# Attention stage of a gated cross-attention block, rewritten as one row of 128 two-tile steps

## The diff under test

The attention stage of all 16 batches is written out as one row of 128 steps `g` of two tiles each (8 steps `m` per batch), without hardware loops. Two energy tiles share a PSUM tensor of two banks, and one row maximum, one bias, one reciprocal and one scale serve both. The weights of skip are rescaled per batch (`wsk`), and V with them, so that skip and V products accumulate in one bank, with one addition to x instead of two. ScalarE makes `u32` (bias and scale of an activation) in place of VectorE, three steps ahead of its use. x has three buffers instead of two. The stores of x1 are whole quarters and are issued by ScalarE. The loads of the LoRA operands are issued three batches before the end, those of W and the bias one batch before. G and V of the next batch are made in steps 3 to 6. The FFN stage is as before.

```diff
-            xb = sb("xb", [P, 2, CT, N], F32)
+            xb = sb("xb", [P, 3, CT, N], F32)
-            LAG = 7
-            GV = {9: 0, 10: 1, 11: 2, 12: 3}
+            STEPS = TPB // 2
+            NG = STEPS * B
+            LAG = 3
+            def ahead(g):
+                n = g + 3
+                return divmod(n, STEPS) if 0 <= n < NG else (None, None)
...
                 @block.sync
+                    for g in range(NG + LAG + 2):
+                        b, m = divmod(g, STEPS)
+                        if 1 <= g <= NG:
+                            turn_p(g - 1)
+                        if m in (1, 2, 4, 6) and b + 2 < B:
+                            q = (1, 2, 4, 6).index(m)
+                            if b > 0:
+                                sp.wait_ge(s_x1_stored[q], 16 * b)
+                            load_x(b + 2, q)
+                        if m == 3 and b + 2 < B:
+                            load_ctx(b + 2)
+                        if g == STEPS * (B - 4) + 7:
+                            load_lora()
+                        if g == STEPS * (B - 2) + 7:
+                            sp.wait_ge(s_lora_in, 16 * (1 + 2 * NADAPT))
+                            load_ffn()
...
                 @block.scalar
+                    def u_make(b, i):
+                        q, ct = divmod(i, CT)
+                        cols = slice(q * CH, (q + 1) * CH)
+                        if i == 0:
+                            act.wait_ge(s_nmr, b + 1)
+                        if 8 * b + i >= 2:
+                            act.wait_ge(s_ul, 8 * b + i - 1)
+                        nc.scalar.activation(u32[:, ct, :], xb[:, b % 3, ct, cols], ACT.Identity,
+                                             bias=nmr[:, b % 2, ct:ct + 1], scale=rstd[:, b % 2, ct:ct + 1]
+                                             ).then_inc(s_u32, 1)
+                        if b > 0:
+                            act.wait_ge(s_att, 8 * (b - 1) + 2 * q + 2)
+                        act.wait_ge(s_u32, 8 * b + i + 1)
+                        nc.scalar.activation(uh[:, ct, cols], u32[:, ct, :], ACT.Copy).then_inc(s_uh, 1)
+                    def store_x1(quarter):
+                        b, q = divmod(quarter, NQ)
+                        cols = slice(q * CH, (q + 1) * CH)
+                        act.wait_ge(s_x1, CT * quarter + CT)
+                        act.dma_start(x1_rows[b, :, :, cols], xb[:, b % 3, :, cols]).then_inc(s_x1_stored[q], 16)
...
+                    for g in range(NG + LAG + 3):
+                        b, m = divmod(g, STEPS)
+                        if g >= 7 and g % 2 == 1:
+                            store_x1((g - 7) // 2)
+                        if g >= NG:
+                            continue
+                        exp_tile(g, 0)
+                        exp_tile(g, 1)
+                        to, i = ahead(g)
+                        if to is not None:
+                            u_make(to, i)
+                        if b + 1 < B:
+                            if m == 2:
+                                ctx_high(b + 1)
+                            if m >= 4:
+                                gv_high(b + 1, m - 4)
+                        p_high(g, 0)
+                        p_high(g, 1)
+                        if m in (1, 3):
+                            scan(2 * b + m // 2)
...
                 @block.vector
+                    def row_max(g):
+                        i = 2 * (g % 2)
+                        dve.wait_ge(s_energy, g + 1)
+                        nc.vector.tensor_reduce(nmax[:, i:i + 2], ps_e[g % 2][:, :, :], AX.X, ALU.max,
                                                 negate=True).then_inc(s_nmax, 1)
+                    def add_piece(n):
+                        b, i = divmod(n, STEPS)
+                        q, ct = divmod(i, CT)
+                        x1 = xb[:, b % 3, ct, q * CH:(q + 1) * CH]
+                        dve.wait_ge(s_att, n + 1)
+                        nc.vector.scalar_tensor_tensor(out=x1, in0=ps_s[ct][:, :], scalar=a_sum[:, b % 2:b % 2 + 1],
+                                                       in1=x1, op0=ALU.mult, op1=ALU.add).then_inc(s_x1, 1)
...
+                    for g in range(NG + LAG + 1):
+                        b, m = divmod(g, STEPS)
+                        to, i = ahead(g)
+                        if g < NG:
+                            row_max(g)
+                            row_bias(g)
+                        if 1 <= g <= NG:
+                            p_low(g - 1, 0)
+                            p_low(g - 1, 1)
+                        if g >= LAG + 1:
+                            add_piece(g - LAG - 1)
+                        if g < NG:
+                            row_sum(g)
+                        n = g + 11
+                        if n < NG + STEPS and n // STEPS < B:
+                            stats_of(n // STEPS, n % STEPS)
+                        if g < NG:
+                            row_scale(g)
+                        if b + 1 < B:
+                            if m == 0:
+                                ctx_absmax(b + 1)
+                            if m == 1:
+                                ctx_scale(b + 1)
+                            if m == 2:
+                                ctx_low(b + 1)
+                            if m == 3:
+                                sum_scale(b + 1)
+                            if m == 4:
+                                aggregate(b + 1)
+                            if m == 5:
+                                shift(b + 1)
+                            if m >= 5:
+                                gv_low(b + 1, m - 5)
+                        if 0 < b < B and m == 0:
+                            gv_low(b, 3)
+                        if b == B - 1:
...
+                            if 2 <= m <= 5:
+                                bt_quarter(m - 2)
...
                 @block.tensor
+                    def energy(g):
+                        b, m = divmod(g, STEPS)
+                        if m % 2 == 0:
+                            pe.wait_ge(s_ul, 8 * b + m + 2)
+                        if m == 0:
                             pe.wait_ge(s_gv, 4 * b + 2)
+                        if g >= 2:
+                            pe.wait_ge(s_exp, 2 * (g - 2) + 2)
+                        for t in range(2):
+                            rows = slice((2 * m + t) * P, (2 * m + t + 1) * P)
+                            split_product(ps_e[g % 2][:, t, :],
+                                          [((uh[:, k, rows], ul[:, k, rows]), (gh[:, b % 2, k, :], gl[:, b % 2, k, :]))
+                                           for k in range(CT)], True, True, s_energy if t else None)
+                    def sum_piece(n):
+                        b, i = divmod(n, STEPS)
+                        q, ct = divmod(i, CT)
...
+                        if n >= 2:
+                            pe.wait_ge(s_x1, n - 1)
+                        if i == 0:
+                            pe.wait_ge(s_wsk, b + 1)
+                        split_product(ps_s[ct][:, :],
+                                      [((wsk[:, b % 2, 0, t, rows], wsk[:, b % 2, 1, t, rows]),
+                                        (uh[:, t, cols], ul[:, t, cols])) for t in range(CT)], True, False, None)
                         if ct == 0:
+                            for k in range(2):
+                                pe.wait_ge(s_pt[k], 16 * (4 * b + q + 1))
+                            if i == 0:
                                 pe.wait_ge(s_gv, 4 * b + 4)
+                        split_product(ps_s[ct][:, :],
+                                      [((vh[:, b % 2, m, rows], vl[:, b % 2, m, rows]),
+                                        (pt[:, q % 2, :, m, :], pt[:, q % 2, :, MT + m, :])) for m in range(MT)],
+                                      False, True, s_att)
+
+                    for g in range(NG + LAG):
+                        b, m = divmod(g, STEPS)
+                        if g < NG:
+                            energy(g)
+                        if b + 1 < B and 3 <= m <= 6:
+                            pe.wait_ge(s_gv, 4 * (b + 1) + (m - 3) - 1)
+                            g_or_v(b + 1, m - 3)
+                        if b == B - 1 and m < 4:
+                            pe.wait_ge(s_gv, 4 * B + m - 1)
+                            transpose_lora_b(m)
+                        if g >= LAG:
+                            sum_piece(g - LAG)
```

More of the change, by code:

```diff
@@ L41 @@
 GV_EXP = -7
+V_EXP = -3
 W_EXP = 14
@@ L171, in flamingo_kernel @@
             rstd = sb("rstd", [P, 2, CT], F32)
-            mean = sb("mean", [P, 2, CT], F32)
-            ps_e = [ps("ps_e0"), ps("ps_e1")]
+            nmr = sb("nmr", [P, 2, CT], F32)
+            w_nat = pf
+            ps_e = [phase.enter_context(nc.psum_tensor(f"ps_e{i}", [P, 2, CH], F32)) for i in range(2)]
+            ps_s = [ps("ps_s0"), ps("ps_s1")]
             ps_g = [ps("ps_g0"), ps("ps_g1")]
```

(205 more changed lines are left out.)

413 lines of the change are left out of this document (159 added, 254 removed).

## What the kernel has to compute

```python
def xattn(up, down, Wq, Wk, Wv, Wskip):          # up = layernorm(x) over the last axis
    q, k, v = Wq @ up, Wk @ down, Wv @ down       # per batch
    energy = einsum('bcn,bcm->bnm', q, k) / sqrt(256)
    att = softmax(energy, axis=-1)                # 2048 x 512 per batch
    return Wskip @ up + einsum('bnm,bcm->bcn', att, v)

def ffn(x, lora_A, lora_B, W, bias, lora_weights):
    h = einsum('bsd,nrd->nbsr', x, lora_A)
    lora_out = einsum('nbsr,nor->bso', h, lora_B * 2.0 * lora_weights)
    return x @ W.T + bias + lora_out

x = x + tanh(g_xattn) * xattn(layernorm(x), ctx, Wq, Wk, Wv, Wskip)
x = x + tanh(g_ffn) * ffn(layernorm(x), lora_A, lora_B, W, bias, lora_weights)
```

## The kernel as it stood

| | |
|---|---|
| time, median of 3 runs | 2511.92 us (2509.67 to 2511.99) |
| the profiled execution's own time | 2510.19 us |
| its span in the profile | 2508.4 us |
| PE busy (share of span), instructions | 2376.8 us (95%), 10976 |
| DVE | 1323.5 us (53%), 2731 |
| ACT | 651.0 us (26%), 1237 |
| POOL | 335.8 us (13%), 250 |
| PE <- POOL ul, waits in the first 1170 us | 57.3 us in 14 waits |
| PE <- ACT pf | 44.8 us in 21 waits, the longest 18.9 us |

### Profiler output for the unedited kernel

The page is one execution under the profiler, slowest core; times in us unless marked ns, Lnnn a source line. Parts: engine busy times, 40 slices in busy tenths (PEclk is TensorE's granted clock), DMA queues, the critical chain, the costliest instruction groups (busy, mean ns, idle before and its releaser), DMA issues.

```text
span 2508.4 us, 30788 instructions
## 1 busy us (share of the span) xinstructions
PE 2376.8 (95%) x10976; PEld 1093.3 (44%) x10976; DVE 1323.5 (53%) x2731; ACT 651.0 (26%) x1237; POOL 335.8 (13%) x250
## 2 busy tenths in 40 slices
PE   5999999899999999699999999999999999999999
PEld 2444444444444444355444444444444444444444
DVE  6888888888888888657232323232323232323230
ACT  3555555455555455334000000000000000000000
POOL 1111111111111111101010101010101010101010
PEclk8999999999999999899999999999999999999999
DMA  4677666666666666855222213131313131313120
GB/s 126 151 160 160 153 154 156 151 150 149 153 149 153 146 154 153 198 185 172 63 92 60 96 56 97 53 98 52 100 50 100 50 100 50 100 50 100 57 61 34
DMA packets 372224, 281.99 MB, mean 112 GB/s; under 512 B 296752, under 2 KB 297776, under 8 KB 363824
## 3 DMA queue, kind: packets, MB, share of 16 engines
q1 hardware_dynamic: 367536, 264.31, 40.6%
q10 hardware_dynamic: 4608, 16.78, 2.1%
HBM read 113.25 MB, written 67.11 MB: 72 GB/s over the span
## 4 chain that ended last, share of the span: by engine, by line
PE 55%; DVE 0%; SPq 0%; DMA 0%; ACT 0%; issue 0%; POOL 0%
PE ps_f L1162 18%; PE ps_f L1164 18%; PE ps_f L1163 18%; PE ps_w L1141 2%; PE ps_w L1138 1%; SPq L951 0%; DVE stats L1037 0%; DVE wl L1087 0%; DMA u<-u2t 0%; DVE u L1055 0%; DVE u2t L1067 0%; DVE xring L1081 0%; DVE u2t L1072 0%; ACT wh L1009 0%; ACT u2t L1016 0%
## 5 line engine op out<-in xcount | busy, mean ns | idle before, releaser
L1162 PE MATMUL ps_f<-wh,u2t 128*128 128x512 f16 x2048 | 776.2, 379 | 1.8 <-DVE u2t L1072 1.8
L1163 PE MATMUL ps_f<-wl,u2t 128*128 128x512 f16 x2048 | 776.2, 379 | 0.0
L1164 PE MATMUL ps_f<-wh,u2t 128*128 128x512 f16 x2048 | 776.2, 379 | 0.0
L1081 DVE SCALAR_TENSOR_TENSOR xring<-ps_f,a_ffn,xring 128x512 f32<-128x512 f32 x128 | 96.0, 750 | 665.6 <-PE ps_f L1164 664.7
L1016 ACT ACTIVATE u2t<-u 128x512 f16<-128x512 f32 x128 | 70.3, 618 | 1196.5 <-DMA u<-u2t 1196.5
L450 ACT ACTIVATE pf<-ps_e,nbias,e_scale 128x512 f32<-128x512 f32 x256 | 198.9, 777 | 422.5 <-DVE nbias L588 422.5
L1162 PEld LDWEIGHTS ps_f<-wh,u2t 128*128 128x128 f16 x2048 | 200.4, 98 | 244.1 <-issue 2.6
L1164 PEld LDWEIGHTS ps_f<-wh,u2t 128*128 128x128 f16 x2048 | 200.4, 98 | 241.6
L1163 PEld LDWEIGHTS ps_f<-wl,u2t 128*128 128x128 f16 x2048 | 200.4, 98 | 241.5
L764 PE MATMUL ps_a<-pt,vh 128*128 128x512 f16 x1024 | 305.1, 380 | 0.0
L764 PE MATMUL ps_e<-gh,uh 128*128 128x512 f16 x512 | 201.1, 393 | 103.7 <-POOL ul L376 57.3
(11 more groups left out here) (114 smaller groups left out, 2183.4 us busy)
## 6 DMA issues: line engine op xcount, KB each, us to landing
xb<-in_x SPq DMA_DIRECT2D x64, 512.0 KB, 4.8
x_scratch<-xb SPq DMA_DIRECT2D x128, 256.0 KB, 3.5
xring<-x_scratch SPq DMA_DIRECT2D x32, 1024.0 KB, 5.4
u<-u2t SPq DMA_DIRECT2D x512, 64.0 KB, 2.0
out<-xring SPq DMA_DIRECT2D x31, 1024.0 KB, 3.9
wscan<-in_L_ffn_W ACTq DMA_DIRECT2D x32, 512.0 KB, 4.1
xring<-in_L_ffn_W SPq DMA_DIRECT2D x12, 1024.0 KB, 5.0
ctxr<-in_ctx SPq DMA_DIRECT2D x16, 512.0 KB, 4.8
```

Source lines behind the costliest of these rows:

```text
L1081: nc.vector.scalar_tensor_tensor(out=o, in0=ps_f[oc][:, :], scalar=a_ffn[:, 0:1], in1=o, op0=ALU.mult, op1=ALU.add).then_inc(s_out, 1)
L1162: nc.tensor.matmul(ps_f[oc][:, :], hi, wh[:, n, :], start=kt == 0, stop=False)
L1163: nc.tensor.matmul(ps_f[oc][:, :], hi, wl[:, n, :], start=False, stop=False)
L1164: ins = nc.tensor.matmul(ps_f[oc][:, :], lo, wh[:, n, :], start=False, stop=kt == KT - 1)
```

## Measured

Slower: a run takes 5.5% more time than it did.

| | before | after |
|---|---|---|
| time, median | 2511.95 us (4 runs) | 2650.99 us (4 runs, 2647.95 to 2651.87) |
| span of the profiled execution | 2508.4 us | 2649.0 us |
| TensorE busy in the span | 2376.8 us (95%) | 2411.3 us (91%) |
| VectorE busy | 1323.5 us | 1127.4 us |
| ScalarE busy | 651.0 us | 740.7 us |

The change made the kernel slower: 2651 us against 2512, a ratio of 1.0553 with a 95% interval of 1.0535 to 1.0571. All of it is in the attention stage: the FFN stage takes 1417 us of the span in both. TensorE does the same 10976 instructions as before, and VectorE does 196 us less.

A forecast was written before the change was run, and what follows sets the result against it. TensorE was taken to bound the attention stage; 57.0 + 1.5 + 2 x 5.3 + 2 x 1.9 = 72.9 us a batch against 64.6, so 120 us for 15 batches plus some 5: 2635 us, range 2585 to 2685.

The forecast's parts named there:

- The bound: Attention stage: TensorE is the bound but not saturated, with 57.0 us of matmuls in a batch of 64.6 us.
- What the change removes: Batch start: the wait for ul, 3.7 to 4.6 us, should go; VectorE's saving alone pays nothing.
- The two new waits: Steps 5 and 6: TensorE's products k=2 and k=3 wait for VectorE's late residuals, 5.3 us each.
- The clock: Behind each new wait of a batch, granted clock is lost as behind the old one, 1.9 us each.
- The sum: Attention batch: 72.9 us against 64.6; taken as 8 us more for 15 batches, 120 us, some 5 for the last.
- the other side: Attention stage: new waits hidden or short, ul wait and clock loss gone; batch 59 us, time 2425 us; faster 0.1.

## Afterwards

### Why the prediction was right

The forecast was 2635 us (2585 to 2685) with 0.87 on slower; 2651 us was measured. The main cause is a placement: TensorE's products k=2 and k=3 for the next batch stand directly behind the energy of steps 5 and 6. Each needs a PSUM bank that VectorE frees, by making a residual of G, only at the end of the same step, after its work on that same energy. With nothing changed but those residuals (and the same step for the lora_b pieces) moved to the front of VectorE's step, the kernel took 2431.6 us instead of 2651.0. The kernel before, with only these residuals (and the lora_b pieces) made late in the same way, took 2644.8 us instead of 2511.5.

**The bound.** Said: TensorE, with 57.0 us of matmuls in a batch of 64.6 us. Right. With the two waits gone a batch took 58.6 us, and from 200 to 790 us TensorE's waits for the context's residual (9.4 us) and for the turned P (2.8 us) were all that was left.

**What the change removes.** Said: the wait for ul, the residual of the normalised x, at the batch start goes, since the normalised x is made three steps ahead; VectorE's saving alone pays nothing. Right but for the place. The wait stands in the middle of a batch, not at its start: the first product for G follows it by one tile (tile 9), so it is in front of tile 8, where the third quarter of the normalised x is first needed.

```profile
646.34 0.38 PE L764 MATMUL ps_g<-ctxh,wth 128*128 128x512 f16 x1
```

The distance from one such wait (640.76 us) to the next is a batch all the same, so the 64.6 us hold. From 200 to 960 us the wait for ul went from 46.7 us in 11 waits to nothing. VectorE's busy time fell by 196 us, while the kernel became 139 us slower. The change with the residuals made early is 80 us faster than before (2431.6 against 2511.5). That TensorE no longer waits for ul, nor loses clock behind it, is read from the traces; no run put that wait back by itself.

**The two new waits.** Said: 5.3 us each. Measured: 4.95 and 4.88 us. Their end is the end of the residual to 0.1 us. The 5.3 us come out only with 1.4 us, the lower of the two figures given, for the P residuals; with 1.7 it is 5.6. The two P residuals did take 1.41 us. The one maximum over both tiles took 1.23 us where two single ones of 0.68 were counted. The rest of the difference is that instructions which stand one behind the other overlap in the profile by up to 0.1 us (the last three end at 370.34, 370.40 and 371.00 and start at 370.19, 370.25 and 370.32), and the estimate added whole lengths.

**The clock.** Said: 1.9 us a wait, the loss seen behind the old wait. Measured: 3.3 us for both. Filling the waits with 20 matmuls each (4.3 us of them) kept the granted clock at 1.00 and took 53 us off, although it is added work. So the 13.1 us a batch are 9.8 us of waiting and 3.3 us of clock. The Trainium skill, page "TensorE: Matmul & The Clock Gate", section "HAM oscillation — how this bites in real kernels", tells of a loop that waits for a DMA in every iteration, so that the clock is lowered every time. The trace agrees for a wait on another engine: in each of the 15 batches the granted clock is 0.50 to 0.56 over the 3.44 us behind the first wait.

**The sum.** Said: 72.9 us a batch by the terms, taken as 8 us more in each of 15 batches (120 us), and 5 us for the last. Measured over eleven successive batches, before and after:

```profile
251.69:964.65 712.96, 653.43 (x3037) 299.09 (x3037) 601.80 (x1420) 366.77 (x715) 114.09 (x121) 0.96 0.66 154
155.47:948.03 792.56, 671.41 (x3037) 308.89 (x3037) 466.22 (x946) 428.21 (x804) 115.61 (x121) 0.95 0.59 139
```

That is 64.8 and 72.05 us a batch, 7.2 more, so 109 us for 15 batches. The whole attention stage, in the kernel before, in the kernel after and with the residuals made early:

```profile
0.00:1090.90 1090.90, 965.23 (x4448) 442.26 (x4449) 890.90 (x2091) 537.24 (x1045) 173.47 (x186) 0.95 0.66 153
0.00:1231.70 1231.70, 999.79 (x4448) 459.21 (x4449) 694.59 (x1404) 626.87 (x1173) 175.39 (x186) 0.92 0.57 136
0.00:1007.70 1007.70, 933.02 (x4448) 436.82 (x4449) 701.13 (x1404) 626.45 (x1173) 175.06 (x186) 0.98 0.69 166
```

It grew by 140.8 us: TensorE is idle for 231.9 us instead of 125.7 (106 us more), and busy 34.6 us longer over the same 4448 matmuls, at a mean granted clock of 0.92 instead of 0.95. With the residuals made early it is 224 us shorter again, 157 us of idle and 67 us of busy time. Of the 140.8 us, 109 are the 15 batches, so 32 lie outside them, where 5 were forecast. This is the term that was mis-sized. Of the 32 us, 22 are idle time: the main parts are 4.3 us more for the weights at the start (15.5 against 11.2 us), a wait of 7.0 us for ctxl in the first batch, and 11 us more near the end (12.4, 8.0 and two of 4.8 us, against one of 18.9 us before). The other 10 us are busy time at the lower clock. That the forecast came within 16 us is in part luck: 11 us too much for the batches and 27 too little for the ends partly cancel.

The waits of 12.4 and 8.0 us are both for the turned P. The queue of SyncE in the kernel after:

```profile
977.75 4.44 SPq L275 DMA_DIRECT2D coef<-in_L_ffn_lora_weights  x8
982.23 10.98 SPq L279 DMA_DIRECT2D u<-in_L_ffn_lora_B  x8
993.31 5.60 SPq L268 DMA_TRANSPOSE pt<-pn  x2
...
1140.62 11.49 SPq L268 DMA_TRANSPOSE pt<-pn  x1
```

The eight loads of lora_B hold the issuing queue for 11.0 us (12.4 us before), and the turn of P that TensorE needs stands behind them. The wait of 8.0 us is of another kind: its turn of P was issued at 1140.62 us, behind the loads of W and the bias, and landed 13.5 us later, against a median of 4.9 us from 200 to 960 us. In the kernel before, the loads of LoRA, W and the bias stood in one row, the turn behind them landed 13.1 us after its issue, and TensorE waited once, for 18.9 us, behind ScalarE, which waited 24.0 us for that turn. So the change issued the LoRA loads two batches earlier and got two waits, 20.4 us in all, in place of one. The queue was held in both places where lora_B was loaded. No run tried another queue, smaller portions or another place for the loads of W, so the cause of these two waits is read from the traces and not shown by a run.

**Where the other side was.** Said: if the waits were hidden, a batch takes 59 us and the kernel 2425 us. The kernel after with the residuals moved forward took 2431.6 us at 58.6 us a batch. So the size of the change's gain was read rightly from the rows of before, and the order of the residuals took it away.

### What to carry to other kernels

When two engines wait for each other in program order, write down for each wait on the bounding engine what stands ahead of the releasing instruction in the other engine's program, and whether that needs something that the bounding engine has only just produced. Where it does, and nothing else is placed ahead of the wait, the wait is exposed in full, however much idle time the releasing engine has on average: VectorE was busy for about 60% of a batch (42.1 of 71.7 us), and the wait still took its whole chain of 4.9 us. Two repairs work, an earlier place for the release (here 219 us) or independent work between the producer and the wait (here 169 us); merging two tiles into one step made this chain longer, 4.95 us against 2.96 us where the same order was put into the kernel before.

The Trainium skill, page "Perfetto Trace Analysis", section "Optimization Strategy", says of a gap that keeps recurring on the engine that should be saturated that it can mean too little SBUF or PSUM for the next tile. Here the gap did recur and its semaphore did guard a PSUM bank, but with the same two banks it went when the instruction that frees one was moved.

### What the runs showed of the hardware

Whether a short wait lowers the granted clock depended on more than its length. In the kernel after with the skip and V product placed before that of G or V, two waits of 1.0 us a batch left it at 1.00. In the kernel before with late residuals, waits of 2.96 us came with different clocks in different batches. Two stretches from the end of a batch's first wait to the end of its second:

```profile
294.05:303.97 9.92, 6.96 (x25) 3.30 (x25) 2.93 (x8) 2.60 (x6) 0.00 (x0) 0.67 0.58 142
...
369.38:376.41 7.03, 4.07 (x24) 2.27 (x25) 2.92 (x8) 2.59 (x6) 0.00 (x0) 1.00 0.77 205
```

The same work and the same wait took 7.03 us at 1.00 and 9.92 us at 0.67. The batch that begins at 369.38 us took 71.4 us. The next took 75.0 us, with 9.92 us at 0.67 in this place too, so 2.9 of the 3.5 us between them lie here. Adding matmuls that nobody needs made the kernel after 53 us faster (2597.6 against 2651.0 us), since the clock stayed up.
